# A routed feed-forward with row rings of six against pairs of two, and GpSimd's scatter nine or six tiles behind its gather

## The chip, the cores and the metric

One NeuronCore of a Trainium2 chip runs the whole program as one launch. The metric is device microseconds from start to end of the program, the median of several runs. The profile's own times are microseconds from the first instruction of the profiled execution. PE is TensorE, PEld its weight loads, DVE is VectorE, ACT is ScalarE, POOL is GpSimd and SP is SyncE, which only issues DMAs here.

## The reference

The program is one "macaron" block on x of shape (4, 256, 256) in fp32: half a feed-forward, attention, half a feed-forward, each behind a layer norm.

```python
x = x + 0.5 * ffn(layernorm(x))
x = x + attention(layernorm(x))      # 16 heads of 128, causal
x = x + 0.5 * ffn(layernorm(x))

def ffn(x):                          # T = 1024 tokens, H = 256, E = 8, top 2
    g, u = split(x @ shared_gate_up_w.T)             # 704 each
    shared = sigmoid(x @ shared_gate_w.T) * (silu(g) * u @ shared_down_w.T)
    probs = softmax(x @ gate_w.T)
    top_w, top_i = top_k(probs, 2);  top_w /= sum(top_w)
    # for each chosen expert e of a token: w1[e] is (352, 256), w2[e] is (256, 176)
    ge, ue = split(x @ w1[e].T);  ye = silu(ge) * ue @ w2[e].T
    return sum over chosen e of top_w * ye + shared
```

Both feed-forwards use the same weights.

## The kernel before

The tokens lie in 8 blocks of 128 (NT). Every fp32 product is done as three fp32r matmuls, high by high, high by low and low by high (`split_matmuls`, L172 to L177, so that all products carry these line numbers), for which ACT writes the high part of an operand and DVE the low part.

A feed-forward (`ffn`, L246, called with tag f0 and then f1) has three stages on PE. First the first half of the shared expert and the routing, which ends in two tables in SBUF: `tok_i`, the token of each slot, and `place`, the row in HBM to which each slot's result goes. Then the **routed stage**: NM = 23 tiles of 128 slots, each tile of one expert. Last the rest of the shared expert (`shared_up` 8 to 11 and `shared_down(1)`).

Tile m of the routed stage goes through these steps:
- POOL: `gather(m)` (L503, the DMA at L507) fetches the 128 token rows of tile m, 1 KB each, from `x_normed` in HBM into the SBUF row buffer `xe`. It is an indirect DMA, for which POOL makes the descriptors itself.
- PE: `tile_in(m)` (L1017, L1021) waits on that DMA and transposes the rows, in two transposes, into PSUM.
- ACT `tile_high` (L571) and DVE `tile_low` (L780) copy the two parts of it to SBUF.
- PE `up` (6 matmuls), ACT `inner_silu` (L614), DVE `inner_mul` (L845), PE `inner_turn` (L1050, two transposes), ACT `inner_high` (L610), DVE `inner_low` (L840), PE `down` (6 matmuls).
- ACT: `tile_out(m)` (L616, L621) copies the result from PSUM to the SBUF row buffer `ye`.
- POOL: `scatter(m)` (L511, the DMA at L513) writes these 128 rows to `y_by_token` in HBM, again an indirect DMA.

All queues are written out by hand; nothing is scheduled. PE's step m is `tile_in(m+1)`, `up(m)`, `inner_turn(m-1)`, `down(m-2)`. ACT's is `tile_high(m+1)`, `inner_silu(m)`, `inner_high(m-1)`, `tile_out(m-2)`. POOL's queue is `gather(m)`, and from m = OUT_LAG on `scatter(m - OUT_LAG)` behind it, and then the scatters that are left; in f0 four lows of weights (L396) stand ahead of gather 2.

The row buffers are rings. XR = 6 buffers for `xe`: gather m waits until tile m - 6 has been transposed. YR = 6 buffers for `ye`: `tile_out(m)` waits until the scatter of tile m - 6 has landed. OUT_LAG is 9. When all scatters have landed, SP loads the results back (`xn` and `rows`, L478) and DVE adds them, weighted, to `x_res` (L874), between the steps of the shared expert's second half.

## Time and profile before

| | us |
|---|---|
| median of 3 runs (571.85 to 579.8) | 574.03 |
| the profiled execution: its own time | 579.8 |
| span of the profiled execution | 578.0 |
| busy: PE / weight loads / DVE / ACT / POOL | 534.1 / 470.3 / 341.9 / 275.2 / 270.0 |
| routed stage of f0, first to last `tile_in` | 62.8 to 113.6 |
| routed stage of f1, first to last `tile_in` | 501.4 to 549.2 |

The profiled execution is the longest of the three runs. A busy share is an average over stages; the attention between the two feed-forwards has no part in the change.

### The profile page before, as it was taken

What the parts mean: (1) busy time and instruction counts of PE and PEld (TensorE: products, weight loads), DVE (VectorE), ACT (ScalarE), POOL (GpSimd) and SP (SyncE); (2) the same over time, 40 slices, a digit from 0 to 9 for tenths busy, and PEclk for the clock granted to TensorE, in tenths of its full rate; (3) what the DMA queues carried; (4) which work ended last, traced back from release to release, by engine and by line L of the source; (5) the groups of instructions that cost most, each with busy time, mean ns of one, the idle gap of its engine ahead of it and who ended that gap; (6) DMA issues with size and microseconds to landing.
All of it is one profiled execution on the core that took longest, in us unless ns stands there. A gap on an engine that the chain in (4) does not pass through costs nothing. (4 is left out here: it accounts for less than half of the span.)

```text
span 578.0 us, 10586 instructions
## 1 busy us (share of the span) xinstructions
PE 534.1 (92%) x3359; PEld 470.3 (81%) x3360; DVE 341.9 (59%) x822; ACT 275.2 (48%) x731; POOL 270.0 (47%) x358
## 2 busy tenths in 40 slices
PE   7867799998799999999999999999999887899997
PEld 3656699987688898888988988889888665799986
DVE  5798555548566464564555636556457578355537
ACT  3635555551165364552644526536355255255541
POOL 2248677751254355443644445525522133367740
PEclk9979899999799999999999999999999898999999
DMA  6524533241200201002001020020000220222334
GB/s 229 167 77 137 176 101 102 100 161 40 83 1 1 74 0 57 18 0 73 0 23 50 0 73 0 0 73 0 0 0 0 95 72 19 63 74 101 109 128 155
DMA packets 19913, 38.00 MB, mean 66 GB/s; under 512 B 2864, under 2 KB 11440, under 8 KB 19888
## 3 DMA queue, kind: packets, MB, share of 16 engines
q1 hardware_dynamic: 15472, 25.62, 13.7%
q0 software_dynamic: 4416, 12.06, 6.1%
q8 instruction: 14, 0.23, 0.2%
q14 instruction: 11, 0.09, 0.0%
HBM read 28.50 MB, written 9.18 MB: 65 GB/s over the span
## 5 line engine op out<-in xcount | busy, mean ns | idle before, releaser
L1256 POOL TENSOR_TENSOR s_a<-s_a,rr_a 128x128 f32<-128x128 f32 x64 | 25.6, 399 | 139.3 <-DVE rr_a L1353 139.3
L1292 ACT ACTIVATE s_a<-s_a,mn_a 128x128 f32<-128x128 f32 (+1 forms) x128 | 57.1, 448 | 27.8 <-DVE mn_a L1347 26.9
L175 PE MATMUL bank<-xT_h,area_h 128*128 128x512 f32 x128 | 56.5, 442 | 2.5 <-PEq L1123 2.5
L507 POOL DMA_INDIRECT xn<-x_normed,tok_i_f x46 | 45.6, 991 | 27.2 <-PE bank L1021 12.1
L1359 DVE SCALAR_TENSOR_TENSOR area_l<-bank,bias_a,area_h 128x256 fp32r<-128x256 f32 x64 | 30.9, 483 | 42.6 <-ACT area_h L1302 42.6
L1343 DVE SCALAR_TENSOR_TENSOR s_a<-bank,cst 128x384 f32<-128x384 f32 x64 | 35.4, 553 | 33.3 <-PE bank L1467 33.3
L176 PE MATMUL bank<-xT_l,area_h 128*128 128x512 f32 x128 | 51.2, 400 | 0.0
L177 PE MATMUL bank<-xT_h,area_l 128*128 128x512 f32 x128 | 51.2, 400 | 0.0
L1302 ACT ACTIVATE area_h<-bank,bias_a 128x256 fp32r<-128x256 f32 x64 | 30.2, 472 | 42.3 <-PE bank L1495 41.2
L1494 PE MATMUL bank<-pT_a,v_a 128*128 128x256 f32 x128 | 39.7, 391 | 4.6 <-ACT pT_a L1297 4.6
L1335 DVE TENSOR_SCALAR qk_a<-bank,bias_a 128x512 f32<-128x512 f32 x32 | 24.0, 751 | 32.4 <-PE bank L177 32.4
L175 PE MATMUL bank<-xT_h,wgu_h 128*128 128x512 f32 x88 | 37.5, 426 | 5.2 <-DVE hs_f L678 5.2
L1347 DVE TENSOR_REDUCE mn_a<-s_a 128x1 f32<-128x128 f32 (+1 forms) x128 | 39.2, 348 | 2.2
L1297 ACT ACTIVATE pT_a<-bank 128x384 f32<-128x384 f32 x64 | 31.0, 485 | 19.2 <-PE bank L1476 17.4
L175 PE MATMUL bank<-area_h 128*128 128x256 f32 x128 | 39.0, 305 | 0.3 <-issue 0.3
L1285 ACT ACTIVATE qk_a<-bank,bias_a 128x512 f32<-128x512 f32 x32 | 21.7, 678 | 36.8 <-PE bank L177 33.2
L1258 POOL TENSOR_TENSOR s_a<-s_a,rr_a 128x256 f32<-128x256 f32 x64 | 39.2, 612 | 0.0
L175 PE MATMUL bank<-area_h,xT_h 128*128 128x256 f32 x128 | 38.7, 302 | 0.0
L1467 PE MATMUL bank<-qk_a 128*128 128x256 f32 x128 | 38.2, 380 | 0.0
L513 POOL DMA_INDIRECT y_by_token<-rows_f,place_f x32 | 31.5, 985 | 12.8 <-issue 7.9
L175 PE MATMUL bank<-w_h,xeT_h_f 128*128 x92 | 34.9, 380 | 2.4 <-ACT xeT_h_f L571 2.0
L177 PE MATMUL bank<-area_h,area_l 128*128 128x256 f32 x128 | 36.2, 283 | 0.0
(176 smaller groups left out, 1683.3 us busy)
## 6 DMA issues: line engine op xcount, KB each, us to landing
area<-in_wqkv SPq DMA_DIRECT2D x8, 768.0 KB, 4.4
xn<-y_by_token SPq DMA_DIRECT2D x12, 256.0 KB, 3.1
area<-in_w SPq DMA_DIRECT2D x8, 352.0 KB
area<-in_w SPq DMA_DIRECT2D x16, 176.0 KB
x_normed<-xn SPq DMA_DIRECT2D x4, 512.0 KB, 3.7
area<-in_wo SPq DMA_DIRECT2D x8, 256.0 KB, 2.6
x_res<-in_x_in SPq DMA_DIRECT2D x4, 256.0 KB, 4.0
area<-in_wgu SPq DMA_DIRECT2D x4, 256.0 KB
```

The costliest lines, as they stand in the source:

```text
L175: pe.matmul(psum, lhs[0], rhs[0], start=first, stop=False)
L176: pe.matmul(psum, lhs[0], rhs[1], start=False, stop=False)
L177: return pe.matmul(psum, lhs[1], rhs[0], start=False, stop=last)
L507: pool.indirect_dma_start(xe[m % XR], None, xd, bass.IndirectOffsetOnAxis(ap=tok_i[:, m:m + 1], axis=0)).then_inc(s_xe[m % XR], 16)
L513: pool.indirect_dma_start(yd, bass.IndirectOffsetOnAxis(ap=place[:, m:m + 1], axis=0), ye[m % YR], None).then_inc(s_yst[m % YR], 16)
L1258: pool.tensor_tensor(s[b][:, P:3 * P], s[b][:, P:3 * P], rr[:, b, 1:2].to_broadcast([P, 2 * P]), ALU.mult).then_inc(s_p, 1)
L1292: act.activation(s[b][:, cols], s[b][:, cols], ACT.Exp, bias=mn[:, b, t:t + 1], scale=-1.0, accum_out=rs[:, b, t:t + 1]).then_inc(s_e, 1)
L1297: act.activation(pT[u % 2][:, :], bank[5 + u % 2][:, 0:3 * P], ACT.Copy).then_inc(s_ptv, 1)
L1343: dve.scalar_tensor_tensor(s[b][:, :], bank[3 + u % 2][:, 0:3 * P], -INV_SCALE, cst[:, C_MASK:C_MASK + 3 * P], ALU.mult, ALU.max).then_inc ...
L1347: dve.tensor_reduce(mn[:, b, t:t + 1], s[b][:, cols], op=ALU.min, axis=AX.X).then_inc(s_mn, 1)
L1467: pe.matmul(b[:, P:3 * P], q[:, t0 + P:t0 + 2 * P], k[:, t0:t0 + 2 * P], start=True, stop=True).then_inc(s_sc, 1)
L1494: pe.matmul(bank[ZB[u % 2]][:, 0:2 * P], v[:, 2 * bt, e], pT[u % 2][:, 0:2 * P], start=True, stop=False)
```

## The change

The rings of six become pairs: `xe` is two buffers and `ye` two, all four in `rows`, and no longer in `xn`. So `gather(m)` waits until tile m - 2 has been transposed, and `tile_out(m)` until the scatter of tile m - 2 has landed. OUT_LAG goes from 9 to 6: scatters enter POOL's queue behind gather 6 and not behind gather 9. The semaphores of the buffers are made anew in each feed-forward, and so the counts waited for begin at zero. ACT's part of the routed stage, which was written out for all 23 tiles, becomes a loop of two tiles per turn. PE's steps keep their order, their loop and their matmuls; DVE's are untouched.

```diff
--- before.py
+++ after.py
@@ -40,9 +40,7 @@
 ADDS = (0, 0, 0, 1, 1, 1)
 WARM = (24, 7, 8, 16, 8, 14)
 STEPS = 6
-OUT_LAG = 9
-XR = 6
-YR = 6
+OUT_LAG = 6
 NST = 4
 EPS = 1e-5
 IGNORE = -100000.0
@@ -143,8 +141,6 @@
         Y_BUF = (2, 3, 0, 1, 4, 5, 2, 3)
         s_y = [sem(f"s_y{b}") for b in range(6)]
         y_in = [0] * 6
-        s_xe = [sem(f"s_xe{b}") for b in range(XR)]
-        s_yst = [sem(f"s_yst{b}") for b in range(YR)]
 
 
 
@@ -261,10 +257,8 @@
                 hT_h = sb("hT_h", [P, SC, HALF], FP32R)
                 hT_l = sb("hT_l", [P, SC, HALF], FP32R)
                 rows = sb("rows", [P, 4, D])
-                lgT = [rows[:, a, :] for a in range(4)]
-                xe = [xn[:, b, :] for b in range(XR)]
-                ye = lgT + [xn[:, b, :] for b in range(XR, NT)]
-                assert len(ye) == YR
+                xe, ye = [[rows[:, a + b, :] for b in range(2)] for a in (0, 2)]
+                lgT = xe + ye
                 xeT_h = [sb(f"xeT_h{b}", [P, KD * P], FP32R) for b in range(2)]
                 xeT_l = [sb(f"xeT_l{b}", [P, KD * P], FP32R) for b in range(2)]
 
@@ -331,6 +325,7 @@
                 s_hl = sem(f"s_hl_{tag}")
                 s_dn = sem(f"s_dn_{tag}")
                 s_dnv = sem(f"s_dnv_{tag}")
+                s_xe = [sem(f"s_xe{b}_{tag}") for b in range(2)]
                 s_tx = sem(f"s_tx_{tag}")
                 s_txh = sem(f"s_txh_{tag}")
                 s_txl = sem(f"s_txl_{tag}")
@@ -342,13 +337,10 @@
                 s_thl = sem(f"s_thl_{tag}")
                 s_ed = sem(f"s_ed_{tag}")
                 s_ye = sem(f"s_ye_{tag}")
+                s_yst = [sem(f"s_yst{b}_{tag}") for b in range(2)]
                 s_add = sem(f"s_add_{tag}")
                 s_out = None if first else sem("s_out")
 
-
-                def ring_uses(m, depth):
-
-                    return (0 if first else -(-(NM - m % depth) // depth)) + m // depth
 
                 jobs = []
                 if first:
@@ -469,8 +461,8 @@
                         sp.dma_start(bias_all[:, :, :], bqkv).then_inc(s_b, 16)
                         sp.dma_start(wo_raw, wo[0]).then_inc(s_woraw, 16)
 
-                    for b in range(YR):
-                        sp.wait_ge(s_yst[b], 16 * ring_uses(b + (NM - 1 - b) // YR * YR, YR) + 16)
+                    sp.wait_ge(s_yst[0], 16 * ((NM + 1) // 2))
+                    sp.wait_ge(s_yst[1], 16 * (NM // 2))
                     for j in range(NT):
                         if Y_BUF[j] in Y_BUF[:j]:
 
@@ -501,18 +493,18 @@
                     pool.wait_ge(s_tok, 1)
 
                     def gather(m):
-                        if m >= XR:
-
-                            pool.wait_ge(s_tx, m - XR + 1)
+                        if m >= 2:
+
+                            pool.wait_ge(s_tx, m - 1)
                         pool.indirect_dma_start(
-                            xe[m % XR], None, xd,
-                            bass.IndirectOffsetOnAxis(ap=tok_i[:, m:m + 1], axis=0)).then_inc(s_xe[m % XR], 16)
+                            xe[m % 2], None, xd,
+                            bass.IndirectOffsetOnAxis(ap=tok_i[:, m:m + 1], axis=0)).then_inc(s_xe[m % 2], 16)
 
                     def scatter(m):
                         pool.wait_ge(s_ye, m + 1)
                         pool.indirect_dma_start(
                             yd, bass.IndirectOffsetOnAxis(ap=place[:, m:m + 1], axis=0),
-                            ye[m % YR], None).then_inc(s_yst[m % YR], 16)
+                            ye[m % 2], None).then_inc(s_yst[m % 2], 16)
 
                     for m in range(NM + OUT_LAG):
                         if m == 2:
@@ -613,22 +605,37 @@
                         act.wait_ge(s_eu, m + 1)
                         act.activation(he[b][:, :], bank[2 + b][:, 0:IM], ACT.Silu).then_inc(s_es, 1)
 
-                    def tile_out(m, b):
+                    def tile_out(m, q, b, guard=True):
                         act.wait_ge(s_ed, m + 1)
-                        if m >= YR:
-
-                            act.wait_ge(s_yst[m % YR], 16 * ring_uses(m, YR))
-                        act.activation(ye[m % YR][:, :], bank[6 + b][:, 0:D], ACT.Copy).then_inc(s_ye, 1)
-
-                    for m in range(NM + 2):
-                        if 0 < m + 1 < NM:
-                            tile_high(m + 1, (m + 1) % 2)
-                        if m < NM:
-                            inner_silu(m, m % 2)
-                        if 0 < m <= NM:
-                            inner_high(m - 1, (m - 1) % 2)
-                        if m >= 2:
-                            tile_out(m - 2, m % 2)
+                        if guard:
+
+                            act.wait_ge(s_yst[b], 16 * q)
+                        act.activation(ye[b][:, :], bank[6 + b][:, 0:D], ACT.Copy).then_inc(s_ye, 1)
+
+                    def step(m, q, b, guard=True):
+
+                        tile_high(m + 1, 1 - b)
+                        inner_silu(m, b)
+                        inner_high(m - 1, 1 - b)
+                        tile_out(m - 2, q - 1, b, guard)
+
+                    tile_high(1, 1)
+                    inner_silu(0, 0)
+                    tile_high(2, 0)
+                    inner_silu(1, 1)
+                    inner_high(0, 0)
+                    step(2, 1, 0, False)
+                    step(3, 1, 1, False)
+                    with act.Fori(2, NM // 2) as i:
+                        step(2 * i, i, 0)
+                        step(2 * i + 1, i, 1)
+                    m = NM - 1
+                    inner_silu(m, 0)
+                    inner_high(m - 1, 1)
+                    tile_out(m - 2, m // 2 - 1, 0)
+                    inner_high(m, 0)
+                    tile_out(m - 1, m // 2 - 1, 1)
+                    tile_out(m, m // 2, 0)
                     if after:
 
                         for t in range(3):
@@ -1014,12 +1021,10 @@
                         shared_up(c)
 
 
-                    def tile_in(r, b, q=0):
-
-                        pe.wait_ge(s_xe[r % XR], 16 * (ring_uses(r, XR) + q + 1))
+                    def tile_in(m, q, b):
+                        pe.wait_ge(s_xe[b], 16 * (q + 1))
                         for k in range(KD):
-                            last = pe.transpose(bank[b][:, k * P:(k + 1) * P],
-                                                xe[r % XR][:, k * P:(k + 1) * P], ident)
+                            last = pe.transpose(bank[b][:, k * P:(k + 1) * P], xe[b][:, k * P:(k + 1) * P], ident)
                         last.then_inc(s_tx, 1)
 
 
@@ -1067,9 +1072,9 @@
                                 next_experts(m + 3)
                         last.then_inc(s_ed, 1)
 
-                    def step(m, r, b, guard=True, q=0):
-
-                        tile_in(r + 1, 1 - b, q)
+                    def step(m, q, b, guard=True):
+
+                        tile_in(m + 1, q + b, 1 - b)
                         up(m, b)
                         inner_turn(m - 1, 1 - b)
                         down(m - 2, b, guard)
@@ -1077,8 +1082,8 @@
 
                     assert AHEAD == 2
                     pe.wait_ge(s_hm, SC + AHEAD - 1)
-                    tile_in(0, 0)
-                    tile_in(1, 1)
+                    tile_in(0, 0, 0)
+                    tile_in(1, 0, 1)
 
                     pe.wait_ge(s_hm, SC + AHEAD)
                     if first:
@@ -1091,18 +1096,18 @@
                         pe.reg_load(reg, tile_e[0:1, 0:1])
                     up(0, 0)
                     next_experts(1)
-                    tile_in(2, 0)
+                    tile_in(2, 1, 0)
                     up(1, 1)
                     next_experts(2)
                     inner_turn(0, 0)
                     pe.wait_ge(s_wh, len(jobs))
                     wait_low(pe, len(jobs) - 1)
-                    step(2, 2, 0, False)
-                    step(3, 3, 1, False)
-                    assert (NM - 5) % STEPS == 0 and STEPS == XR
+                    step(2, 1, 0, False)
+                    step(3, 1, 1, False)
+                    assert (NM - 5) % STEPS == 0
                     with pe.Fori(0, (NM - 5) // STEPS) as i:
                         for k in range(STEPS):
-                            step(STEPS * i + 4 + k, 4 + k, k % 2, q=i)
+                            step(STEPS * i + 4 + k, STEPS // 2 * i + 2 + k // 2, k % 2)
                     m = NM - 1
                     up(m, 0)
                     inner_turn(m - 1, 1)
```

On POOL, in f0, before the change. The rows begin with the first two gathers; `area_l` and `w_l` are the lows of weights, and `s_tx` counts transposed tiles:

```order
15 L507 DMA xn<-x_normed,tok_i_f 128x256 [waits s_tok_f0,s_xd_f0]
16 L507 DMA xn<-x_normed,tok_i_f 128x256
17 L396 TENSOR_TENSOR w_l<-area,w_h 128x704 [waits s_wh_f0]
18 L396 TENSOR_TENSOR area_l<-area,area_h 88x512 [waits s_wh_f0] x3
19 L507 DMA xn<-x_normed,tok_i_f 128x256 x4
20 L507 DMA xn<-x_normed,tok_i_f 128x256 [waits s_tx_f0] x4
21 L513 DMA y_by_token<-rows_f,place_f 5120x256 [waits s_ye_f0]
22 L507 DMA xn<-x_normed,tok_i_f 128x256 [waits s_tx_f0]
```

The same place of POOL's queue in the changed kernel, where the gather is L499 and the scatter L505:

```order
15 L499 DMA rows_f<-x_normed,tok_i_f 128x256 [waits s_tok_f0,s_xd_f0]
16 L499 DMA rows_f<-x_normed,tok_i_f 128x256
17 L388 TENSOR_TENSOR w_l<-area,w_h 128x704 [waits s_wh_f0]
18 L388 TENSOR_TENSOR area_l<-area,area_h 88x512 [waits s_wh_f0] x3
19 L499 DMA rows_f<-x_normed,tok_i_f 128x256 [waits s_tx_f0] x5
20 L505 DMA y_by_token<-rows_f,place_f 5120x256 [waits s_ye_f0]
21 L499 DMA rows_f<-x_normed,tok_i_f 128x256 [waits s_tx_f0]
```

Before, the first scatter stood behind ten gathers, of which the last four wait for a transposed tile. Now it stands behind seven, and all from the third on wait for one. Behind it gathers and scatters alternate in both, and at the end 9 scatters stood alone, now 6 (the seventh of the closing row of 7 belongs to the last gather).

On ACT, before, two tiles of the 23; `s_yst0` is the first semaphore by which a `tile_out` (L621) waits for a landed scatter, at tile 6:

```order
81 L610 ACTIVATE heT_h_f<-bank 88x256 [waits s_th_f0]
82 L621 ACTIVATE xn<-bank 128x256 [waits s_ed_f0]
83 L571 ACTIVATE xeT_h_f<-bank 128x256 [waits s_tx_f0]
84 L614 ACTIVATE he_f<-bank 128x176 [waits s_eu_f0]
85 L610 ACTIVATE heT_h_f<-bank 88x256 [waits s_th_f0]
86 L621 ACTIVATE rows_f<-bank 128x256 [waits s_yst0,s_ed_f0]
87 L571 ACTIVATE xeT_h_f<-bank 128x256 [waits s_tx_f0]
```

In the changed kernel the loop of the routed stage, two tiles a turn, from its first `inner_silu` on (L563 is `tile_high`, L606 `inner_silu`, L602 `inner_high`, L613 `tile_out`):

```order
71 L606 ACTIVATE he_f<-bank 128x176 [waits s_eu_f0]
72 L602 ACTIVATE heT_h_f<-bank 88x256 [waits s_th_f0]
73 L609 REGISTER_ALU
74 L612 ISA [waits s_ed_f0]
75 L613 ACTIVATE rows_f<-bank 128x256 [waits s_yst0_f0]
76 L562 REGISTER_ALU
77 L563 ACTIVATE xeT_h_f<-bank 128x256 [waits s_tx_f0]
78 L606 ACTIVATE he_f<-bank 128x176 [waits s_eu_f0]
79 L602 ACTIVATE heT_h_f<-bank 88x256 [waits s_th_f0]
80 L613 ACTIVATE rows_f<-bank 128x256 [waits s_yst1_f0,s_ed_f0]
81 L629 REGISTER_ALU
82 L629 COMPARE_AND_BRANCH
```

The four activations of a tile stand in the order of before; three register instructions, a separate wait and a branch for two tiles are new, and every `tile_out` of the loop waits for a scatter, where before the first six waited for none.

## Rows read from the trace of the kernel before

**Rows 1.** Busy time by stretch: length, PE, PEld, DVE, ACT, POOL (counts), PEclk, DMA share, GB/s.

```profile
42.00:48.00 6.00, 4.12 (x35) 3.25 (x34) 5.20 (x9) 3.56 (x6) 6.00 (x4) 1.00 0.42 116
...
66.00:72.00 6.00, 4.73 (x22) 4.29 (x23) 2.93 (x7) 1.60 (x4) 4.78 (x5) 0.72 0.86 279
...
76.81:107.66 30.85, 30.85 (x230) 30.02 (x229) 16.07 (x43) 17.95 (x58) 23.54 (x24) 1.00 0.31 103
512.42:543.29 30.87, 30.87 (x231) 30.03 (x229) 16.05 (x43) 18.02 (x58) 23.55 (x24) 1.00 0.31 103
```

**Rows 2.** Timeline of POOL in f0: start, length, line, operation, idle before.

```profile
64.01 1.24 POOL L507 DMA_INDIRECT xn<-x_normed,tok_i_f  x1 [0.15 <-issue]
...
75.51 1.00 POOL L513 DMA_INDIRECT y_by_token<-rows_f,place_f  x1 [0.97 <-ACT rows_f L621]
76.81 0.98 POOL L507 DMA_INDIRECT xn<-x_normed,tok_i_f  x1 [0.30 <-issue]
...
107.66 0.97 POOL L507 DMA_INDIRECT xn<-x_normed,tok_i_f  x1 [0.30 <-PE bank L1021]
...
119.75 0.96 POOL L513 DMA_INDIRECT y_by_token<-rows_f,place_f  x1 [0.36 <-ACT rows_f L621]
121.02 0.97 POOL L513 DMA_INDIRECT y_by_token<-xn,place_f  x1 [0.30 <-issue]
```

**Rows 3.** Timeline of PE in f0: an idle time, `tile_in` of tiles 3, 4, 21, 22, later work.

```profile
66.86 1.05 PE L183 MATMUL bank<-rank_w 128*128 128x256 bf16 x8 [3.43 <-DVE hs_f L678]
...
72.22 0.38 PE L1021 MATMUL bank<-cst,xn 128*128 128x128 f32 x2
...
74.65 0.38 PE L1021 MATMUL bank<-cst,xn 128*128 128x128 f32 x2
...
111.38 0.38 PE L1021 MATMUL bank<-cst,xn 128*128 128x128 f32 x2
...
113.50 0.38 PE L1021 MATMUL bank<-cst,xn 128*128 128x128 f32 x2
...
119.92 0.39 PE L175 MATMUL bank<-xT_h,wgu_h 128*128 128x512 f32 x1
...
134.70 0.39 PE L175 MATMUL bank<-wd_h,hT_h_f 128*128 128x256 f32 x1 [0.22 <-DVE x_res L692]
```

**Rows 4.** Timeline of f1: `tile_in` of tiles 0 and 1, and the gather behind.

```profile
501.18 0.59 PEld L1021 LDWEIGHTS bank<-cst,xn 128*128 128x128 f32 x4
501.41 0.60 PE L1021 MATMUL bank<-cst,xn 128*128 128x128 f32 x4
```

**Rows 5.** Timeline of POOL in f1: a gather that waited for PE, last gather, last scatter.

```profile
502.06 0.95 POOL L507 DMA_INDIRECT xn<-x_normed,tok_i_f  x1 [6.49 <-PE bank L1021]
...
543.29 0.97 POOL L507 DMA_INDIRECT xn<-x_normed,tok_i_f  x1 [0.31 <-PE bank L1021]
...
556.69 0.97 POOL L513 DMA_INDIRECT y_by_token<-xn,place_f  x1 [0.30 <-issue]
```

**Rows 6.** Timeline of PE in f1: `tile_in` of tiles 4 and 22, then `up(22)`.

```profile
510.26 0.38 PE L1021 MATMUL bank<-cst,xn 128*128 128x128 f32 x2
...
549.06 0.38 PE L1021 MATMUL bank<-cst,xn 128*128 128x128 f32 x2
...
551.23 0.42 PE L175 MATMUL bank<-w_h,xeT_h_f 128*128 x1
```

**Rows 7.** The scatter's line in f0: count, ns min/median/max, landing.

```profile
L513 POOL DMA_INDIRECT y_by_token<-rows_f,place_f x16: 965/988/999, 75.5 to 119.8; - x16
...
DMA to landing us min/median/max: 2.4/2.4/2.9
```

**Rows 8.** Timeline of ACT: `tile_out` and `tile_high` of one step.

```profile
111.58 0.38 ACT L621 ACTIVATE xn<-bank 128x256 f32<-128x256 f32 x1 [0.34 <-PE bank L177]
111.86 0.38 ACT L571 ACTIVATE xeT_h_f<-bank 128x256 fp32r<-128x256 f32 x1
```

**Rows 9.** Timeline of DVE: `tile_low` of the same step.

```profile
112.27 0.42 DVE L780 TENSOR_TENSOR xeT_l_f<-bank,xeT_h_f 128x256 fp32r<-128x256 f32 x1 [0.58 <-ACT xeT_h_f L571]
```

## The prediction

> **What bounds the kernel now.** I read first the busy times by stretch, then the timelines of PE and POOL side by side through the routed stages, then the scatter's own line. In the middle of both routed stages PE is busy without a gap, 30.85 us of 30.85, at the full clock (granted clock 1.00, its 2.4 GHz level), while POOL shows 23.54 us of work in the same stretch [rows 1]. By that share POOL seems to have a quarter to spare. Its timeline says otherwise: each gather and each scatter has 0.30 us ahead of it that is put down to issue, which no wait explains [rows 2]. From gather 10 at 76.81 to gather 22 at 107.66 there are 12 pairs of a gather and a scatter in 30.85 us, 2.571 us a pair [rows 2]. PE's step takes 2.12 us, from `tile_in(21)` at 111.38 to `tile_in(22)` at 113.50 [rows 3]. So POOL is the slower of the two by 0.45 us a tile, and PE doesn't feel it, because POOL begins ahead: gather 22 is issued 5.84 us before PE needs it in f0, and 5.77 us before in f1 [rows 2, 3, 5, 6]. The lead is made at the start, where eight gathers (2 to 9) go out from 64.01 on and no scatter stands among them [rows 2], while PE still waits and works through tiles 0 to 4 [rows 3]. The ring of six holds this lead. The change takes the ring away, so the question is what POOL's pace does to PE.
>
> **The start, with pairs of buffers.** Gather m + 2 now follows `tile_in(m)`. The release takes 0.65 us: in f1 the transposes of tiles 0 and 1 begin at 501.41 and the gather that waited for tile 0 starts at 502.06 [rows 4, 5]. Gathers 0 and 1 are issued long before, as now. For gathers 4 and 5 I ask whether they come in time. Gather 5 follows `tile_in(3)` at 72.22, so it starts at 72.9, and `tile_in(5)`, a step behind 74.65, wants it at 76.8 [rows 3]: 3.9 us. From the start of a gather to the transposes no row shows the time, since no `tile_in` ever waited. The nearest row is the scatter, a transfer of the same size from the same engine, which lands 2.4 us after its issue, at most 2.9 [rows 7]; PE adds the weight load that goes ahead of the transposes, 0.23 us [rows 4], and a release. I take 2.8 us, between 2.6 and 3.3. So the first tiles cost nothing, and PE keeps its times up to `tile_in(4)`.
>
> The Trainium skill (page "DMA: Bandwidth & Descriptors", section "Anatomy of one DMA — SWDGE (gpsimd) path") gives a DMA issued by GpSimd about 2.0 us and its bytes over 436 GB/s. By that a gather of 128 KB would take an estimated 2.3 us; the trace has 2.4 us for the scatter [rows 7], and with 2.3 the forecast below would move by 0.2 us.
>
> **The routed stage behind it.** Gather 6 follows `tile_in(4)` at 74.65, so it starts at 75.30 in f0 and, behind 510.26, at 510.91 in f1 [rows 3, 6]. From here on a scatter stands behind every gather (lag 6 and no longer 9), and 16 pairs lie between gather 6 and gather 22. Does anything make a pair longer than POOL's own 2.571 us? Four loops could.
> - Buffer of `xe`: gather k, 2.8 us to its transposes, 0.65 us to gather k + 2, 3.45 us, against two pairs, 5.14 us. It doesn't bind, and has 1.7 us in hand.
> - Scatter k - 6 behind gather k needs `tile_out(k-6)`, which is done about a microsecond earlier. The first, scatter 0, was released by `tile_out(0)` at 75.51 [rows 2], and now wants to start at 75.30 + 1.27. It doesn't wait either.
> - Buffer of `ye`: `tile_out(k-4)` must wait for the landing of scatter k - 6, which is gather k's start + 1.27 + 2.4 = + 3.67 us. PE's `down(k-4)` would allow it at about + 2.3, so ACT now stands about 1.4 us in every tile, with `tile_high(k)` queued behind it, for which DVE's `tile_low(k)` and then PE's `up(k)` wait. Counted on: `tile_out` from + 3.8, `tile_high` 0.28 us later, `tile_low` 0.41 after that and 0.42 long [rows 8, 9], so PE may start `up(k)` at about + 5.0. PE reaches it at + 2.57 + 2.8 + 0.1 = + 5.5. So this wait is new and hidden, by 0.5 us. Were it not, PE would stand later by the difference once, and not once a tile, since the turn of POOL's queue still sets the pace.
> - PE itself: 2.12 us of work in 2.57.
>
> ACT's loop adds three register instructions, a wait and a branch for two tiles. ACT is busy 17.95 of 30.85 us [rows 1], so 12.9 us of idle time cover them; I take them at nothing. If that cover were gone, the half microsecond above is what they could use up.
>
> So gather 22 starts 16 x 2.571 = 41.14 us behind gather 6, at 116.44 in f0 and at 552.05 in f1, and `tile_in(22)` 2.8 us later, at 119.24 and 554.85. Before they were 113.50 and 549.06 [rows 3, 6]: **5.74 and 5.79 us** later. At the very end there is no `tile_in` ahead of `up(22)`: it follows `tile_in(22)` by 2.17 us [rows 6], which is + 4.97 on the count above against the + 5.0 of its operand; I add 0.1 us each. Together **11.7 us**.
>
> **Does the end of a feed-forward pass it on?** PE goes from the last tile straight into the shared expert's second half (119.92) and from there on waits 0.22 us in all until the adds [rows 3], so its lateness goes through. POOL's side gives a second account: from gather 6 on 40 instructions are left, the last one 39 x 1.285 = 50.1 us behind 75.30, at 125.4, against 121.02 [rows 2], 4.4 us later; in f1 561.0 against 556.69 [rows 5], 4.3 later. That is less than PE's 5.8, so the last scatters will wait on PE's tiles, as 119.75 does now [rows 2], and not delay more. It is also the floor: even if PE could absorb everything, the results for SP's loads would come 4.4 us later. Nothing of the attention is touched.
>
> The sum against the profiled execution's own time is 579.8 + 11.7 = 591.5 us. That execution was the longest of three; set on the median, 574.03 + 11.7 = **585.7 us**, 2.04% more. A measurement of this kernel can tell about 2% from no change, and the forecast sits on that line.
>
> **Rivals.**
> *Two buffers are enough, no slowdown.* Mechanism: a gather takes 3.45 us round its loop and two of PE's steps 4.24, so the fetch stays hidden. It holds if POOL can do a pair in 2.12 us, and decides from there. For it speaks that POOL is busy only 23.54 of 30.85 us; if the 0.30 us ahead of each DMA shrank to under 0.08 when fewer transfers are in flight, the pair would fit. Against it: the gap was 0.30 already at the start of f0, among gathers alone [rows 2]. The time would be 574.0, or a few tenths less where the last results arrive sooner. This is also what the Trainium skill says in general (page "Trainium Kernel Development and Optimization", section "Best Practices": double-buffer, to overlap DMA with compute); by it alone the change costs nothing. Chance 0.06.
>
> *Part of it is absorbed.* If only the floor of POOL's queue counted, 4.4 + 4.3, the time would be 582.7. For that PE would have to run ahead of its gathers, which pairs forbid. With small shortfalls counted in (9 to 11 us), chance 0.12.
>
> *Transfers land later than 2.4 us.* The pace stays, but every late microsecond comes once on `tile_in(22)` and once, beyond 0.5 us, through `tile_out` and ACT. At 2.9 us and above, say 1.5 to 2 us in each feed-forward on top, 11.7 + 3.5 = 15.2, 589.2 us. The loop of `xe` would stretch the pace itself from 1.7 us more on. Chance 0.12.
>
> *TensorE's clock falls in the gaps.* PE will now stand 0.45 us in each 2.57. Behind 3.43 us of idle time the clock did fall [rows 3], to a mean of 0.72 over 66 to 72 [rows 1], its 1.2 GHz level for about half of it. But from 42 to 48 PE was busy only 4.12 of 6.00 us, less than the 83% to come, and kept 1.00 [rows 1]. If it fell for a third of the 34 late tiles, a step at half clock takes at most 4.24 us for 2.57, so 11 x 1.7 = 19 us more, 604. The Trainium skill (page "TensorE: Matmul & The Clock Gate", section "A second HAM failure mode: psum-queue depth-cycling") has a kernel in which short stalls between groups of matmuls make the clock go up and down, which is this case. Chance 0.05.
>
> **How the numbers follow.** The forecast's own case, 11.2 to 12.6 us (landing 2.6 to 3.2), has 0.65: 585.2 to 586.7 on the median. The median itself may stand elsewhere, as its runs span 571.85 to 579.8, and the range takes 3 us for it below and above. It reaches from 581, which takes in most of the absorbed case, to 591, which takes in late landings and leaves out the clock. Slower by over 2% means more than 11.5 us: 0.41 of the forecast's 0.65, and the cases of late landings and the clock, 0.17, together 0.58. Within 2% are 0.24 of the forecast, the absorbed case, 0.12, and 0.04 of the first rival: 0.40. Faster by over 2% has the other 0.02 of it, for what the smaller number of transfers in flight might give back.
>
> **What the profile of the changed kernel would show.** PE's idle time put down to the gather's DMA at `tile_in`, about 0.45 us on each tile from 8 on, some 6 us in each feed-forward; gathers 2.57 us apart and the 0.30 us gaps as before; POOL's first idle times ahead of gathers 4, 5 and 6; ACT waiting at `tile_out` for the scatter's landing, about 1.4 us a tile; `up` never waiting for `tile_low`; granted clock 1.00 through the stage; attention as long as before. The prediction is wrong if POOL's gathers come closer than 2.5 us or wait for PE in mid-stage, if `up` waits on ACT and DVE, or if the clock falls.

## The result, and the profile after

| | before | changed |
|---|---|---|
| median of five runs each, side by side | 574.03 | 590.56 |
| their range | 570.97 to 579.8 | 587.53 to 592.87 |
| ratio, with its 95% interval | | 1.027 [1.023, 1.031] |
| longer series: median of 25 runs, of 23 runs | 575.85 | 588.28 |
| profile: span, mean granted clock | 578.0, 0.975 | 596.5, 0.989 |

The changed kernel is slower by 2.7% in the side-by-side measurement, 16.5 us by its medians; the medians of the longer series, of which not all runs were side by side, lie 12.4 us apart. The forecast was 585.7, with 581 to 591. The profiled execution of the changed kernel is longer than every timed one (spans 584.3 to 591.0 in the 23), so its extra microseconds are not all the change's, and a second and a third profile of the same kernel stand below.

From the page of the changed kernel, totals by engine, and the groups of the gather (L499), the scatter (L505) and `up`'s first matmul (L171): busy, mean ns, idle before them.

```profile
PE 536.5 (90%) x3359; PEld 466.1 (78%) x3360; DVE 339.5 (57%) x822; ACT 273.4 (46%) x731; POOL 271.4 (46%) x358
...
L499 POOL DMA_INDIRECT rows_f<-x_normed,tok_i_f x46 | 45.8, 995 | 49.4 <-PE bank L1027 30.1
...
L505 POOL DMA_INDIRECT y_by_token<-rows_f,place_f x46 | 45.5, 988 | 19.6 <-issue 11.6
...
L171 PE MATMUL bank<-w_h,xeT_h_f 128*128 x92 | 34.4, 374 | 17.9 <-DVE xeT_l_f L787 15.5
```

Busy times of two stretches of 36 us, one in each routed stage, with the columns of [rows 1]:

```profile
79.00:115.00 36.00, 29.04 (x194) 25.75 (x194) 12.79 (x36) 14.10 (x48) 23.56 (x24) 1.00 0.26 88
521.00:557.00 36.00, 29.82 (x203) 26.59 (x202) 13.04 (x36) 14.82 (x48) 23.59 (x24) 1.00 0.26 87
```

POOL does the work of 12 pairs, 23.56 us, in 36 us and no longer in the 30.85 of [rows 1]. PE, which had no gap in that stretch, is busy 29 of 36 us. The work is the same; the clock is 1.00.

`tile_in` in the timeline of PE, tiles 4, 8, 10 and 22 of f0, and (from 514.91 on) tiles 4 and 22 of f1, answering [rows 3, 6]:

```profile
72.31 0.38 PE L1027 MATMUL bank<-cst,rows_f 128*128 128x128 f32 x2
...
82.16 0.38 PE L1027 MATMUL bank<-cst,rows_f 128*128 128x128 f32 x2
...
87.85 0.40 PE L1027 MATMUL bank<-cst,rows_f 128*128 128x128 f32 x2
...
124.14 0.38 PE L1027 MATMUL bank<-cst,rows_f 128*128 128x128 f32 x2
...
514.91 0.38 PE L1027 MATMUL bank<-cst,rows_f 128*128 128x128 f32 x2
...
567.11 0.38 PE L1027 MATMUL bank<-cst,rows_f 128*128 128x128 f32 x2
```

From `tile_in(4)` to `tile_in(22)` it takes 51.83 and 52.20 us; before 38.85 and 38.80. This distance, called the **stage** from here on, is the measure by which all profiles are compared. The forecast had 44.6. The timeline of POOL in f0 answers [rows 2] and shows both what was forecast and what was not:

```profile
69.13 0.94 POOL L499 DMA_INDIRECT rows_f<-x_normed,tok_i_f  x1 [3.69 <-PE bank L1027]
70.53 0.95 POOL L499 DMA_INDIRECT rows_f<-x_normed,tok_i_f  x1 [0.46 <-issue]
72.97 0.95 POOL L499 DMA_INDIRECT rows_f<-x_normed,tok_i_f  x1 [1.49 <-PE bank L1027]
...
82.85 0.99 POOL L505 DMA_INDIRECT y_by_token<-rows_f,place_f  x1 [0.30 <-issue]
85.01 0.97 POOL L499 DMA_INDIRECT rows_f<-x_normed,tok_i_f  x1 [1.17 <-PE bank L1027]
86.28 0.99 POOL L505 DMA_INDIRECT y_by_token<-rows_f,place_f  x1 [0.30 <-issue]
87.58 0.97 POOL L499 DMA_INDIRECT rows_f<-x_normed,tok_i_f  x1 [0.30 <-issue]
...
91.05 0.97 POOL L499 DMA_INDIRECT rows_f<-x_normed,tok_i_f  x1 [1.20 <-PE bank L1027]
```

Gathers 4 and 6 wait 3.69 and 1.49 us for PE, gather 5 has 0.46 us ahead of it, and gather 6 comes 0.66 us behind `tile_in(4)`: as forecast. Then, in this execution, every second gather, 8 to 22, has about 1.2 us ahead of it and not 0.3: a cycle of two tiles in 6.04 us (85.01 to 91.05 for gathers 10 and 12), where two pairs of 2.571 would be 5.14. The waits between 79 and 115 us (total, times, longest):

```profile
PE bank L171 <- DVE xeT_l_f L787: 5.9, 5, 1.4
...
POOL rows_f L499 <- PE bank L1027: 4.8, 4, 1.2
```

The last line names PE, but PE can't have been what these gathers waited for. Gather 10 waits for `tile_in(8)` alone, which began at 82.16 and was over at 82.54; POOL stood from 83.84 to 85.01. Gather 12 needs `tile_in(10)`, over at 88.25, and POOL stood from 89.85 to 91.05. The same holds for all eight such gathers of f0. So the 0.9 us more is time that POOL's own queue lost for a reason that the profile doesn't show, and it makes the stage: 16 x 2.571 + 8 x 0.9 = 48.3 us from gather 6 to gather 22, and 48.31 and 48.38 were measured. `up` also waits for `tile_low`, which the forecast had hidden by half a microsecond; but from gather 22 to `tile_in(22)` it is 2.86 us in f0 and 3.16 in f1, where the forecast had 2.8, so that those waits cost the stage 0.1 and 0.4 us at most. So the first profile shows two costs, both of them POOL's pace: the loss of its lead, and this cycle. Which of them belongs to the kernel is the first question for the experiments.

### The profile page after: what moved, and what is told of

Read it like the earlier page. It is cut to its first block and busy times, and to the rows that moved or that the text cites. A ratio compares the mean times of both kernels' runs of the same rounds, so it can differ in the third digit from the quotient of the medians.

```text
span 596.5 us, 10712 instructions
## 1 busy us (share of the span) xinstructions
PE 536.5 (90%) x3359; PEld 466.1 (78%) x3360; DVE 339.5 (57%) x822; ACT 273.4 (46%) x731; POOL 271.4 (46%) x358
## 5 line engine op out<-in xcount | busy, mean ns | idle before, releaser
L499 POOL DMA_INDIRECT rows_f<-x_normed,tok_i_f x46 | 45.8, 995 | 49.4 <-PE bank L1027 30.1
L171 PE MATMUL bank<-xT_h,area_h 128*128 128x512 f32 x128 | 56.3, 440 | 2.5 <-PEq L1128 2.5
L505 POOL DMA_INDIRECT y_by_token<-rows_f,place_f x46 | 45.5, 988 | 19.6 <-issue 11.6
L171 PE MATMUL bank<-w_h,xeT_h_f 128*128 x92 | 34.4, 374 | 17.9 <-DVE xeT_l_f L787 15.5
L1307 ACT ACTIVATE area_h<-bank,bias_a 128x256 fp32r<-128x256 f32 x64 | 30.3, 473 | 42.2 <-PE bank L1500 41.1
L787 DVE TENSOR_TENSOR xeT_l_f<-bank,xeT_h_f 128x256 fp32r<-128x256 f32 x46 | 19.5, 423 | 46.4 <-issue 41.1
L171 PE MATMUL bank<-xT_h,wgu_h 128*128 128x512 f32 x88 | 36.2, 412 | 5.2 <-DVE hs_f L685 5.2
L171 PE MATMUL bank<-area_h 128*128 128x256 f32 x128 | 39.0, 304 | 0.3 <-issue 0.3
L171 PE MATMUL bank<-area_h,xT_h 128*128 128x256 f32 x128 | 38.7, 302 | 0.0
```

What stands on the lines that cost most here:

```text
L171: pe.matmul(psum, lhs[0], rhs[0], start=first, stop=False)
L499: pool.indirect_dma_start(xe[m % 2], None, xd, bass.IndirectOffsetOnAxis(ap=tok_i[:, m:m + 1], axis=0)).then_inc(s_xe[m % 2], 16)
L505: pool.indirect_dma_start(yd, bass.IndirectOffsetOnAxis(ap=place[:, m:m + 1], axis=0), ye[m % 2], None).then_inc(s_yst[m % 2], 16)
```

## The experiments

The theory is the forecast's: POOL's turn of 2.571 us sets the pace as soon as its lead is gone. The rivals: the ACT loop, or the round trip through a pair of buffers, makes the time. All experiments are changes of the kernel before, unless another one is named; for those its line numbers hold (gather L507, scatter L513, `tile_in` L1021).

| run | edit | stage f0 / f1 | time, median | ratio to before |
|---|---|---|---|---|
| before | | 38.9 / 38.8 | 575.85 to 576.7 | |
| changed, first profile | | 51.8 / 52.2 | 590.56 | 1.027 [1.023, 1.031] |
| `e1_flat` | pairs, lag 6, ACT written out | 44.5 / 44.5 | 587.73 | 1.0242 [1.0157, 1.0327] |
| `e2_lag6` | lag 6 alone | 43.5 / 43.6 | 585.14 | 1.0197 [1.011, 1.0285] |
| `e3_xr2` | pair for `xe` alone | 43.3 / 43.2 | 587.69 | 1.0221 [1.0137, 1.0304] |
| `e4_yr2` | pair for `ye`, lag 6 | 43.6 / 43.6 | 585.39 | 1.0198 [1.0112, 1.0285] |
| `e5_after_flat` | changed, ACT written out | 45.6 / 44.6 | 590.54 | 1.0302 [1.0253, 1.035] |
| `e6_after_again` | changed, again | 44.5 / 45.2 | 588.69 | 1.0267 [1.0219, 1.0315] |
| `e7_act_loop` | ACT loop alone | 38.8 / 38.8 | 576.13 | 1.001 [0.9966, 1.0054] |
| `e8_xr3` | ring of three for `xe` | 41.1 / 41.1 | 582.79, one run | |
| `e9_lag7` | lag 7 alone | 40.8 / 40.9 | 581.07 | 1.0091 [1.0049, 1.0133] |
| `e10_lag8` | lag 8 alone | 39.1 / 38.7 | 577.36 | 1.0017 [0.9992, 1.0043] |
| `e11_relieved` | pairs, lag 6, fewer gathers | 39.1 / 38.9 | 578.08 | 1.002 [0.9977, 1.0064] |
| `e12_after_third` | changed, third profile | 45.6 / 45.5 | 591.34, one run | |

Each ratio stands as it was recorded, with its 95% interval. It isn't the quotient of the medians beside it, which is lower in the first six experiments (587.73 / 576.7 = 1.019 in the first, 588.69 / 576.0 = 1.022 for the changed kernel again). The intervals of the first four lie clear of 1.00 but on both sides of 1.02, so that the times alone don't rank them; the stages do.

**Pairs and lag, without the ACT loop.** The edit:

```diff
-OUT_LAG = 9
-XR = 6
-YR = 6
+OUT_LAG = 6
+XR = 2
+YR = 2
```

> Pairs of buffers in both rings and scatter lag 6 as in the changed kernel, but ACT's part written out for every tile as before, and the buffers in the places of before. Theory A (POOL's queue and the pairs set the pace, as predicted, and more by a cycle of two tiles that the pairs force): the time stays at that of the changed kernel, about 590. Theory B (the loop on ACT with its register waits costs what the forecast missed): the time falls to the forecast, about 585 or 586, and POOL's gathers stand 2.57 us apart.

The stage is 44.5 us twice, 5.7 more than before, where the forecast had 5.74 and 5.79. No cycle of two tiles is there, and so the forecast's mechanism is what this kernel shows. Its time, 587.73, lies between the two that were expected (about 590, and 585 or 586) and decides nothing.

**Lag 6 alone** (`OUT_LAG = 6`, rings of six).

> Rings of six as before, only the scatter lag from 9 to 6. By the prediction's working the ring of six still lets eight gathers out ahead but three scatters now stand among them, so PE has a lead of 2 to 3 gathers less of about 1.3 us each; the lead of 5.8 us shrinks to about 2, which still covers it: no change, 574, within 2 us. If scatters early in the queue are what costs, 578 or more.

This was wrong: the lag alone costs 4.7 us in each stage. The timeline of POOL in f0 shows why (gathers 5 and 6, then scatter 0):

```profile
66.62 0.95 POOL L507 DMA_INDIRECT xn<-x_normed,tok_i_f  x1 [0.30 <-issue]
67.88 0.95 POOL L507 DMA_INDIRECT xn<-x_normed,tok_i_f  x1 [0.31 <-issue]
74.14 1.00 POOL L513 DMA_INDIRECT y_by_token<-rows_f,place_f  x1 [5.31 <-ACT rows_f L621]
```

POOL's queue is in order. Scatter 0 comes to its head after gather 6 and waits 5.31 us there for the first result, and gathers 7, 8 and 9, whose buffers are free, wait behind it. With lag 9 those gathers were out by then, and that was POOL's lead. The count that follows: scatter 0 is clear 2.16 us behind `tile_in(4)` (its start and a turn's 1.3), then come 21 minus lag pairs and the landing. For lag 6 that is 2.16 + 15 x 2.571 + 2.8 = 43.5, and 43.5 and 43.6 were measured. Since it was fitted to this run, it needed a test of its own (lags 7 and 8, below).

**The pair for `xe` alone** (`XR = 2`, lag 9, `YR = 6`).

> Only the gather ring is a pair; the result ring has six buffers, lag 9, ACT written out. Prediction's working: PE loses its lead and goes at POOL's 2.57 us once scatters alternate, from gather 9 on, 13 pairs instead of 16: about 4 to 4.5 us per feed-forward, 583. If the two-tile cycle comes from the gather ring alone, gathers come 3.0 us apart on average as in the changed kernel and it is 588 or more; if it comes from the wait for landed scatters it is gone here.

The stages are 43.3 and 43.2, 4.4 to 4.5 us more than before, as expected. The time was not: 583 was forecast and 587.69 measured. What the forecast left out stands behind the stage. With lag 9, nine scatters are left behind the last gather, and POOL has no lead any more, so they end late. Its last scatter of f0, with `tile_in(22)` at 118.76:

```profile
128.82 0.97 POOL L513 DMA_INDIRECT y_by_token<-xn,place_f  x1 [0.30 <-issue]
```

That is 10.1 us behind `tile_in(22)`, where the kernel before had 7.5. DVE's last write to `x_res` in f0 ends 31.5 us behind `tile_in(22)` and not 29.6, and in f1 the end comes 30.5 us behind it and not 28.9. With the stages that makes 12.3 us in the profile. A shorter lag costs lead at the start and spares scatters at the end.

**The pair for `ye` alone**, which needs the shorter lag (`YR = 2`, `OUT_LAG = 6`, `XR = 6`).

> Only the result ring is a pair, lag 6; the gather ring has six buffers. Prediction's working: ACT waits at tile_out for the landing of the scatter two tiles back, which POOL issues behind six gathers; as PE would go at 2.12 us and POOL makes a pair in 2.57, ACT's wait pulls PE back to POOL's pace, so the lead is lost in another way: about 5 us per feed-forward, 584. If the gather ring alone is the cost of the change, this is no slower than before, 574.

Stages of 43.3 and 43.6. The pair for `ye` adds nothing to what its lag costs alone. Each part by itself takes most of the lead away (4.4 and 4.8 us a stage), both together 5.7: the losses don't add up. Undoing one of them would have bought back about 1 us a stage.

**The changed kernel with ACT's loop written out, and the changed kernel again.** The first edit, in the changed kernel:

```diff
-                    with act.Fori(2, NM // 2) as i:
+                    for i in range(2, NM // 2):
```

> The changed kernel in everything, its buffers and semaphores too, only the loop on ACT written out for each tile. Theory A (in-order queue of POOL and the pairs): the routed stage from tile_in(4) to tile_in(22) takes 44.5 us, as in the first experiment, against 38.9 before, and the time is 11 us over before. The changed kernel's own profiled execution had 51.8 and 52.2 us there. Theory B (the loop on ACT makes the rest): this kernel then shows 44.5, and the difference to the changed kernel, timed in the same call, says what the loop costs when nothing is profiled: up to 13 us a feed-forward if the profile tells the truth, 1 to 3 us in all if the profiled execution of the loop is an exception, since it was longer (span 596.5) than every timed run of that kernel (584 to 591).

> The changed kernel itself, for the comparison with the one whose ACT loop is written out. Forecast's working alone: 11.2 to 11.7 us over before, 2.0%. If ACT's loop costs on every execution, 14 to 17 us over before, and the profile shows again gathers 6.05 us apart by twos.

Looped and written out are alike, 588.69 and 590.54, stages 44.5 to 45.6: the loop is not what costs. Their medians lie 12.7 and 14.5 us above the 576.0 of the kernel before, and not 11 to 11.7 as by the forecast's working; a part of that is accounted for below. The timeline of POOL in the second profile of the changed kernel, gathers 5 and 6 and the turns from gather 9 on:

```profile
73.69 0.95 POOL L499 DMA_INDIRECT rows_f<-x_normed,tok_i_f  x1 [1.40 <-PE bank L1027]
76.16 0.94 POOL L499 DMA_INDIRECT rows_f<-x_normed,tok_i_f  x1 [1.52 <-PE bank L1027]
...
83.87 0.97 POOL L499 DMA_INDIRECT rows_f<-x_normed,tok_i_f  x1 [0.30 <-issue]
85.15 0.99 POOL L505 DMA_INDIRECT y_by_token<-rows_f,place_f  x1 [0.30 <-issue]
86.44 0.97 POOL L499 DMA_INDIRECT rows_f<-x_normed,tok_i_f  x1 [0.30 <-issue]
```

A turn is 86.44 - 83.87 = 2.57 us, with no wait for PE in it. The waits from 77 to 118 us of the same profile:

```profile
ACT rows_f L613 <- DMA y_by_token<-rows_f,place_f: 16.6, 14, 2.3
...
PEld bank L1027 <- DMA rows_f<-x_normed,tok_i_f: 3.9, 9, 1.8
...
PE bank L1027 <- DMA rows_f<-x_normed,tok_i_f: 1.8, 2, 1.6
POOL rows_f L499 <- issue: 4.9, 16, 0.3
```

ACT waits 16.6 / 14 = 1.2 us at a `tile_out` for a landed scatter (forecast: 1.4), and `up` has no line here: the wait is hidden, as forecast. POOL's L499 has no wait for PE here, and the first profile's cycle was absent. The forecast's sign of 0.45 us of PE idle at each tile is not there in that form: the gaps show as 3.9 us in 9 waits of the weight load, of which one is a late gather's, and on PE itself as 1.8 us in 2. The busy times of nearly the same stretch:

```profile
77.00:117.00 40.00, 37.90 (x262) 34.47 (x261) 16.99 (x49) 20.28 (x66) 30.54 (x32) 1.00 0.30 103
```

PE counts as busy for 37.90 of 40 us there, since matmuls that start 0.12 us apart are shown as 0.28 us long, which covers most of a gap; that it is paced by POOL shows in the 2.57 us between tiles.

**The ACT loop alone**, in the kernel before, six tiles a turn so that the rings of six stay:

```diff
+                    with act.Fori(0, 2) as i:
+                        for k in range(6):
+                            m, r = 6 * i + 8 + k, 8 + k
+                            tile_high(m + 1, (r + 1) % 2)
+                            inner_silu(m, r % 2)
```

> The kernel before with rings of six and lag 9, but 12 of ACT's 23 tiles in a loop of six tiles a turn, two turns, with the waits against registers. Theory B in its strong form: the loop alone costs some us in each feed-forward, for 12 tiles about 0.6 of what 19 cost. Theory C (the loop's cost appears only where ACT stands in a wait on which POOL and PE hang, in the pairs): no change from before, stage 38.9 us.

Ratio 1.001 [0.9966, 1.0054], stages of 38.8: the loop costs nothing that these runs can tell.

**A ring of three for `xe`** (`XR = 3`, lag 9).

> A gather ring of three, result ring six, lag 9, ACT written out. By the counting that the first experiments bore out: gather 9, the last without a scatter ahead, follows tile_in(6), one step and 2.12 us later for each buffer taken away below five; gather 22 comes 13 pairs of 2.571 us later and tile_in(22) 2.8 us after that. Stage from tile_in(4) to tile_in(22): 2 x 2.12 + 0.65 + 13 x 2.571 + 2.8 = 41.1 us, against 38.9 before and 43.3 with a ring of two. If depth matters in another way, for example through the memory that the transfers use, 38.9 or 43.3.

41.1 and 41.1, as counted. The third buffer bought back 2.1 to 2.2 us a stage, one tile of PE's work.

**Lags 7 and 8.**

> Rings of six for both buffers and every loop written as before; only OUT_LAG is 7. Theory (POOL's queue is in order, and the first scatter, at its head, waits for the first tile_out): the queue is clear 2.16 us behind tile_in(4), and behind it stand 14 gathers with a scatter each up to gather 22, so tile_in(22) comes 2.16 + 14 x 2.571 + 2.8 = 41.0 us behind tile_in(4), where lag 6 had 43.5 and lag 9 has 38.8: 2.1 to 2.2 us more in each feed-forward than before, 4.3 in all, about 580 against 576. Rival (a lag of 6 costs because more transfers are in flight beside PE's work, and not by the place of the first scatter): no such step, 7 stands nearer to 9 or to 6 by no rule, and the first scatter doesn't stand at the head of the queue.

> As the run with lag 7, with OUT_LAG 8. By the same count POOL would reach 2.16 + 13 x 2.571 + 2.8 = 38.4 us, which is less than PE's own 38.8, so the stage is as long as before, 38.8 to 39.0, and the time as before, within 1 us: the shortest lag that is free. Rival: the cost falls evenly from 6 to 9, then 8 would still have 1 to 1.5 us in each feed-forward.

41.0 was expected and 40.8 and 40.9 measured; then 38.8 to 39.0 against 39.1 and 38.7. The time follows, 1.0091 and 1.0017. Scatter 0 waits 2.43 us at the head of the queue in the run with lag 8 as well, but the gathers that went ahead are enough:

```profile
71.47 0.94 POOL L507 DMA_INDIRECT xn<-x_normed,tok_i_f  x1 [0.30 <-issue]
74.85 1.00 POOL L513 DMA_INDIRECT y_by_token<-rows_f,place_f  x1 [2.43 <-ACT rows_f L621]
```

The longer lags can't be had with the pair for `ye`: with lag 9, `tile_out(2)` would wait for scatter 0, which stands behind gather 9, which waits for `tile_in(7)`, behind which PE would stand without `tile_out(2)`. That is argued from the order of the queues and was not tried.

**Pairs with POOL relieved.** The pairs and lag of the first experiment; from tile 2 on odd tiles are not fetched, and PE transposes tile 1's rows in their place.

```diff
                         if m >= XR:
+                            if m % 2:
+                                return
```

> Pairs for both buffers and lag 6, written out as in the flat run, with one change: from tile 2 on the odd tiles are not fetched. PE transposes the rows of tile 1 again in their place, so the results of the odd tiles are wrong, and all other work is as it was: every matmul, copy and scatter, and the two waits of the pairs for every even gather and for every tile_out. POOL has 3 DMAs for two tiles, 3 x 1.285 = 3.86 us, less than PE's 4.24. Theory (POOL's pace sets the stage, and the pairs only take its lead away): the stage falls from 44.5 back to 38.8 to 39.4 us, and the time to within 2 us of the kernel before, in spite of pairs. Rival A (the round trip through a pair sets the pace: release, gather, landing, and scatter, landing, tile_out, tile_high): the ye loop has the same form as before, the stage stays above 42 us. Rival B (the late landings that the pairs expose are worth a microsecond or more in each stage): 39.8 to 41.

With both pairs and lag 6 in place, the stage is 39.1 and 38.9. The stretch 80.5 to 111 (columns of [rows 1]):

```profile
80.50:111.00 30.50, 30.50 (x227) 29.57 (x226) 15.75 (x43) 18.18 (x58) 20.66 (x22) 1.00 0.25 91
```

And POOL's turns of two tiles in its timeline:

```profile
84.58 0.98 POOL L509 DMA_INDIRECT xn<-x_normed,tok_i_f  x1 [0.71 <-PE bank L1026]
85.86 0.98 POOL L515 DMA_INDIRECT y_by_token<-rows_f,place_f  x1 [0.30 <-issue]
87.14 0.97 POOL L515 DMA_INDIRECT y_by_token<-rows_f,place_f  x1 [0.30 <-issue]
88.83 0.98 POOL L509 DMA_INDIRECT xn<-x_normed,tok_i_f  x1 [0.72 <-PE bank L1026]
```

PE is without a gap, two tiles take 4.25 us, and now POOL waits for PE. The even tiles still go the whole way round their buffer (transposes, release, gather, landing) within two of PE's steps, and every `tile_out` still waits for the scatter two before it, and it costs nothing. So POOL's pace sets the stage, and the pairs' round trips don't. (The run also lessens the number of transfers in flight, which it can't tell apart; that the gathers of the other runs stand at 2.57 us, each with POOL's own 0.97, 0.99 and twice 0.30, speaks for POOL.)

**The changed kernel, a third profile.**

> The changed kernel itself, unchanged, for a third profile. Its first profile had a cycle of two tiles (gathers 6.05 us apart in pairs, stage 51.8 and 52.2 us), its second none (44.5 and 45.2). If the cycle is an exception of one execution, the stage is 44.3 to 45.6 us here too and the profile's span about 585 to 588. If the kernel has two ways of running, one of them may show the 6.05 us again, and then a span of 594 to 597.

Stages 45.6 and 45.5, no cycle of two tiles; the span, 589.5, is above the 585 to 588 that were expected. In three of four profiles with the changed kernel's pairs and lines, the one with ACT written out included, the stage is 44.5 to 45.6; the cycle was in one execution only.

What lies between 44.5 and 45.6 can be read. In the timeline of the third profile, f0: PE's late `tile_in(11)`, gather 13, which it releases, PE's `tile_in(12)`, and gather 14, which is late.

```profile
92.40 0.56 PE L1027 MATMUL bank<-cst,rows_f 128*128 128x128 f32 x2 [1.63 <-DMA rows_f<-x_normed,tok_i_f]
...
93.26 0.97 POOL L499 DMA_INDIRECT rows_f<-x_normed,tok_i_f  x1 [0.30 <-PE bank L1027]
...
96.21 0.38 PE L1027 MATMUL bank<-cst,rows_f 128*128 128x128 f32 x2
...
96.87 0.97 POOL L499 DMA_INDIRECT rows_f<-x_normed,tok_i_f  x1 [1.34 <-PE bank L1027]
```

Busy times and clock of the same profile in stretches of 2 us:

```profile
92.00:94.00 2.00, 1.60 (x6) 1.48 (x7) 0.42 (x1) 0.72 (x2) 1.70 (x2) 0.65 0.39 133
94.00:96.00 2.00, 2.00 (x10) 1.89 (x10) 0.61 (x2) 0.70 (x2) 1.23 (x2) 0.50 0.22 66
96.00:98.00 2.00, 2.00 (x17) 1.97 (x17) 0.63 (x3) 1.06 (x4) 0.97 (x1) 1.00 0.18 70
```

Its DMA queues from 89 to 93 us (packets, MB, share of 16 engines' time):

```profile
q0 software_dynamic: 140, 0.39, 30.9%
q8 instruction: 1, 0.02, 1.6%
```

A gather lands late and PE stands 1.63 us. That alone doesn't cost the pace: gather 13 still starts in its turn. But the granted clock falls to 0.50, the 1.2 GHz level, until about 96, the transposes take 0.56 and not 0.38 us, `tile_in(12)` comes 3.81 us behind `tile_in(11)`, and gather 14 waits 1.34 us for it and not 0.30. That 1.04 us is lost for good, and the stage is 1.1 longer than 44.5. Late gathers, and what followed, in the three later profiles with these lines (the clock is that of stretches of 2 us):

| profile, stage | fetch of instructions | late `tile_in` starts | PE stood | lowest clock behind it | stage |
|---|---|---|---|---|---|
| `e12_after_third`, f0 | 90.19 to 91.19 | 92.40 | 1.63 | 0.50 | 45.6 |
| `e12_after_third`, f1 | 528.70 to 530.20 | 531.65 | 0.82 | 0.50 | 45.5 |
| `e6_after_again`, f0 | 90.74 to 91.99 | 93.21 | 1.58 | 1.00 | 44.5 |
| `e6_after_again`, f1 | 526.87 to 528.24 | 529.46 | 1.47 | 0.55 | 45.2 |
| `e5_after_flat`, f0 | 89.34 to 90.85 | 92.06 | 1.93 | 0.50 | 45.6 |
| `e5_after_flat`, f1 | 526.30 to 527.26 | 528.48 | 0.85 | 1.00 | 44.6 |

In `e12_after_third`, f1, PE stood another 0.66 us at `up`, at 532.75, before the clock fell. The second column is the packet of 16 KB of the queue that the profile calls instruction (1.6% of 16 engines in 4 us is the 1.0 us of the first line). Each late `tile_in` starts 1.21 to 1.22 us behind the end of that packet, in one case 1.45. The late part of the gather is one of 16: in `e5_after_flat` the other recorded parts of gather 11 are in at 89.9 to 90.2 and the last at 92.02. Of these six stages only those are long in which the clock fell. With the ring of six and lag 6 (`e2_lag6`, f1) PE stood 1.72 us at 524.13 and the clock fell as well, but the stage was 43.6 us and 43.5 in f0: there the next gathers need not wait for the late transposes. That a part of the gather waits behind the instruction packet on a DMA engine of its own is inferred from the times; no run moved the fetch.

## Why the prediction was right, and where its size was off

The predicted 585.7 is 4.9 us below the measured 590.56, which lies inside the range, and slower by over 2% was given the largest chance. The sum itself, 11.7 us or 2.04%, sat on that line; that the measured 2.7% lies clear of it owes to terms that the prediction had at nothing, and in that much the verdict was luck.

*POOL's pace without its lead.* Right. Gathers are 2.57 us apart; POOL first waits at gathers 4 to 6; a ring of three costs 2.3 us a stage and lags of 7 and 8 cost 2.0 and nothing, as the same count said before those runs, and relief of POOL gives the stage back with the pairs in place.

*Release, start and landing.* Right: gather 6 came 0.66 us behind `tile_in(4)` (0.65), and a stage with no fall of the clock is 44.5 us against the forecast 44.6. The 2.8 us from a gather to its transposes held. So did the Trainium skill's rule for a DMA issued by GpSimd (page "DMA: Bandwidth & Descriptors", section "Anatomy of one DMA — SWDGE (gpsimd) path") as far as the traces can tell: with its estimated 2.3 us in place of the 2.4 of the rows the forecast stage would have been 44.5.

*The wait of ACT at `tile_out`, hidden by 0.5 us.* Right in the later profiles (1.2 us a tile, forecast 1.4, and none to two waits of `up` for `tile_low` in a stage, 1.2 us at most). In the first profile it was not hidden: `up` waited 5.9 us in 5 times, which the prediction had named as a sign of being wrong. Even there POOL's queue set the pace, as the prediction said it would: the 0.9 us of every second tile was lost ahead of POOL's gathers, with PE's part long done. That POOL could need more than 2.571 us for a pair stood nowhere in the prediction.

*"Granted clock 1.00 through the stage."* This is the step that failed. The rival of the clock was priced as one in three late tiles and given 0.05. What happens is smaller and nearer: no steady cost from the short gaps at each tile (1.00 from 77 to 117 us in the second profile), but one fall, 3.4 us long, behind one late gather, in four of the six stages in the table of late gathers, worth 0.7 to 1.1 us each. The Trainium skill's page "TensorE: Matmul & The Clock Gate", section "A second HAM failure mode: psum-queue depth-cycling", has frequent short idle times between groups of matmuls make the clock go up and down; the short gaps of this kernel did not do that.

*"The last scatters will wait on PE's tiles, and not delay more."* Half a microsecond too little at each end. The last scatter of f0 in the second profile of the changed kernel, answering the end of [rows 2]:

```profile
128.60 0.97 POOL L505 DMA_INDIRECT y_by_token<-rows_f,place_f  x1 [0.81 <-ACT rows_f L613]
```

DVE's last write to `x_res` in f0, in the kernel before and in that profile:

```profile
142.25 0.88 DVE L692 SCALAR_TENSOR_TENSOR x_res<-bank,gates_r_f,x_res 128x256 f32<-128x256 f32 x2
149.28 0.88 DVE L699 SCALAR_TENSOR_TENSOR x_res<-bank,gates_r_f,x_res 128x256 f32<-128x256 f32 x2
```

The last scatter stood 7.5 us behind `tile_in(22)` and now 8.6 us (128.60 - 120.02). The last write to `x_res` ended 29.6 us behind `tile_in(22)` and now 30.1, and in f1 the time from `tile_in(22)` to the end went from 28.9 to 29.3 or 29.4 us. So each end costs 0.4 to 0.5 us. The pair for `ye` is not the reason: with six buffers and lag 6 (`e2_lag6`) the last scatter comes 8.1 us behind and the two ends are 30.1 and 29.4 all the same, and with pairs and POOL relieved the end of f1 is 28.8. The extra comes where PE reaches its last tiles at POOL's pace; which wait makes it was not followed further.

*The sum.* Over the eight stages of the first experiment and of the three profiles in the table of late gathers the mean is 45.0 us, 6.2 above 38.8; twice that and 0.9 for the two ends is 13.3 us, against 11.7. The ratio of the side-by-side runs, 1.023 to 1.031, means 13.2 to 17.8 us on 574.03 (their medians are 16.5 apart), so up to 4.5 us may be left without an account; the longer series are only 12.4 apart. Single profiles can't settle it, since the work between the two stages, from `tile_in(22)` of f0 to `tile_in(0)` of f1, took 383 to 388 us in them without order, 387.9 in that of the kernel before. The first profile's cycle, 7 to 8 us a stage, would fill what is left if it came in a part of the executions, but nothing shows that it does, and the 23 runs, all with shorter spans than that profile, speak against the full cycle in any of them.

*Transfers land later*, the rival with 0.12, holds in part: not all landings are later, but one gather in most stages is, and what it costs goes through the clock. *Two buffers are enough* fell: its condition, POOL able to do a pair in 2.12 us, was made true in the relieved run, and then it held.

*The level.* The forecast was set on a median of three, 574.03; 25 runs have 575.85. With that level the same sum would have read 587.5.

## What to carry over

When an engine that feeds another is slower per step than its consumer, look for the lead that hides it, and count how the ring's depth and the place of the first blocking instruction in the feeder's in-order queue build that lead: each can take most of it away alone, and the losses don't add up. Follow the lag to the other end too, where it says how many instructions the feeder still has to do. Judge buffers by the feeder's time per step with its issue gaps, not by its busy share or by the round trip through a buffer. Without the lead there is no cover against the odd late transfer either. In a pair its price is not the stall itself but what it sets off (0.7 to 1.1 us a stage); with a ring of six, in the single case on record, it cost 0.1. And when a wait is put down to an engine, look whether that engine's part was not over before the wait began.

## What the runs showed of the hardware

- Two 16 KB transfers of the instruction queue, each 0.9 to 1.6 us long, fell into every routed stage of all 14 profiles. In the table of late gathers, the second went with a last part of 16 that landed 0.6 to 1.8 us behind the others of its gather. In the kernel before, the same packet (88.38 to 89.72) left PE without a gap.
- The granted clock fell to 0.50 for 3.4 us behind single stalls of TensorE of 1.47, 1.63, 1.72 and 1.93 us in the middle of dense work, and behind two in a row of 0.82 and 0.66; not behind others of 0.85, 1.58 and 1.74 (`e4_yr2`, f1). Nor did it in the first profile, where PE stood 0.7 to 1.5 us again and again.
- The cycle of two tiles, 6.04 us against 5.14, came in both stages of one execution of the changed kernel and in none of the two others. It is 0.9 us more ahead of every second gather in POOL's queue, at times when what the gather waits for was done. Its cause is open.
